# A norm's last power behind the stage boundary, stacks and bias set at other times, and an experts' end on three engines

## The chip, the core and the metric

The kernel runs on one core of a Trainium2 chip. A core has TensorE (in the profile PE, its weight loads PEld), VectorE (DVE), ScalarE (ACT), GpSimd (POOL) and SyncE (SP), which here issues nearly all DMAs. SBUF is the on-chip memory, PSUM the memory that TensorE writes. The metric is the device time of one execution in microseconds; the median of several runs counts.

## The reference

The kernel computes eight residual layers on a batch of 8 sequences of 256 tokens with 128 channels, all in float32. Cut to what matters:

```python
x = x + state_space(layernorm(x))       # selective scan, 16 states
x = x + lora_ffn(layernorm(x))          # top-1 of 8 LoRA experts over one ffn, then + wo_b
x = x + long_conv(layernorm(x))         # convolution over 256 positions, own norm with gamma, beta
x = x + lora_ffn(layernorm(x))
x = x + attention(layernorm(x))         # 16 heads of 8, rotary, output bias b_out
x = x + ffn_block(layernorm(x))         # see below
x = x + attention(layernorm(x))         # 16 heads of 8, masked, output bias bo
x = x + ffn_block(layernorm(x))

def layernorm(x):                       # no gain, no shift
    return (x - mean(x)) / sqrt(var(x) + 1e-5)

def ffn_block(x):
    y = ln(x + mha_over_batch(x), g1, be1)
    return ln(y + top1_of_8_experts(y), g2, be2)     # ln with gain g2 and shift be2
```

## The kernel before, in words

The 2048 tokens lie in SBUF as 16 tiles of 128 tokens (partitions) by 128 channels: `m.x` is the residual, `m.xn` the normed copy. Four tiles are a group, so there are 4 groups (`GROUPS`), and nearly every step goes group by group. After the setup and the first norm the network is a row of stages: `state_space`, `lora_ffn`, `long_conv`, `lora_ffn`, `attention` (attention 1), `batch_attention`, `experts` (the first experts), `attention` (attention 2), `batch_attention`, `experts`. Each stage is one block: every engine has its own program in it, the programs wait for each other by semaphores, and at the end of a block all engines wait for each other before any starts the next.

The norm between two layers is split over a boundary. At the end of a stage VectorE takes statistics of each finished group of `m.x` (`group_stats`, L273 to L281: four `bn_stats`, four `bn_aggr`, the negated mean, the variance plus epsilon). GpSimd raises the latter to the power -0.5 (`group_power`, L288), which is `m.rstd`. At the head of the next stage VectorE subtracts and scales all 16 tiles (`normed_group`, L324), TensorE turns them (`turn_group`, L333), ScalarE copies them to SBUF (`copy_group`, L340). `normed_group` waits for nothing, since all four powers lie ahead of the boundary.

In `attention` the queries and keys are kept as three bfloat16 parts each. VectorE makes the parts of batches 0 and 1 itself (L1421 to L1440), with GpSimd's help for the rest (L1579, L1583); GpSimd makes those of the other batches (`split_parts`, L1547 to L1565). SyncE writes the parts to DRAM (`puts`) and reads them back as stacks (`gets`, `q_stack`, `k_stack`); TensorE multiplies stack by stack. GpSimd sets the three slots of the stacks before use (`clear_stack`, L1569, L1570), the first at the head of its program, the other two after its work for batches 0 and 1; the first `gets` of a slot waits for that. The output bias is added to the whole of `m.x` in one GpSimd instruction (L1595) between the splits of batches 2 and 3; VectorE's `add(b)` of a batch's result waits for it. `add(b)` comes three steps of the batch loop after batch b's scores begin.

In `long_conv` GpSimd builds the matrix `flip` at its head (L948, L950); TensorE's first products (L969) need it and the first normed group.

At the end of `experts` each token's result is fetched by DMA, TensorE adds the residual `y` to it in PSUM (`summed`, L2106), and a second norm with gain `m_rows[3]` and shift `m_rows[4]` (the shift is added to `m.x` beforehand, L2247) forms the new `m.x`: VectorE takes statistics of a group of `summed`, GpSimd the power, and VectorE does the rest in `finish(g)`, four instructions (x - mean) * gain (L2258), four `m.x` += that * rstd (L2263), one group behind the statistics. In the first experts (`out is None`) the statistics of `m.x` for the next stage follow at once, and GpSimd takes their powers after the first four. The second experts write the result out.

## Time and profile before

| | |
|---|---|
| median of 3 runs | 1288.92 us (1283.59 to 1290.24) |
| the profiled execution | 1292.3 us |
| its span, first to last instruction | 1291.0 us |
| TensorE busy | 945.5 us (73%) |
| VectorE busy | 771.8 us (60%) |
| GpSimd busy | 513.8 us (40%) |
| ScalarE busy | 462.3 us (36%) |
| mean granted clock of TensorE | 0.884 of full speed |

The busy shares are means over stages that differ much. A row of a timeline gives the start, the time to the end of the last of `x` instructions merged into it, the engine, the line of the code, the operation, output and input, and in brackets how long the engine had been idle before and what released it. A releaser such as PEq or POOLq is an engine's instruction queue; a stage boundary shows up as one.

### The profile page before, as it was taken

Reading aid. Unit: us, or ns where it says so; the run is one execution under the profiler, and the core shown is the slowest. Engines: PE = TensorE matmul, PEld = TensorE weight load, DVE = VectorE, ACT = ScalarE, POOL = GpSimd, SP = SyncE. Lnnn points to the kernel's source line nnn. Section 1 sums busy time; section 2 is a strip of 40 time slices with the busy share of each in tenths; the row PEclk is TensorE's granted clock in tenths of the full one; section 3 lists DMA queues with packets and bytes.
Section 4 is the critical chain, followed back from the end, with each engine's and each line's share of the span. In section 5 each row is a group of like instructions: output and inputs, shape, how many; then the busy total and the mean of one; then the engine's idle time right before and its main releaser. Section 6 shows DMA issues by size and latency. Waiting matters only on the chain. (4 is left out here: it accounts for less than half of the span.)

```text
span 1291.0 us, 17616 instructions
## 1 busy us (share of the span) xinstructions
PE 945.5 (73%) x5998; PEld 574.5 (44%) x5998; DVE 771.8 (60%) x1672; ACT 462.3 (36%) x884; POOL 513.8 (40%) x398
## 2 busy tenths in 40 slices
PE   1967797677698487568887894981478889695894
PEld 1322232222355345345554463970345566354782
DVE  4189956999324623676874775427545665577334
ACT  3243324333122221135555771210124445484120
POOL 3159940999304212763500213753611200202672
PEclk9968998898899789679999896995769999899897
DMA  5053004320270000434330301120523330001122
GB/s 212 4 212 114 16 1 146 119 81 1 76 185 2 1 1 1 120 90 123 78 87 2 131 2 47 45 61 11 142 68 92 96 100 3 1 1 34 39 49 74
DMA packets 68414, 85.99 MB, mean 67 GB/s; under 512 B 5504, under 2 KB 57704, under 8 KB 65640
## 3 DMA queue, kind: packets, MB, share of 16 engines
q1 hardware_dynamic: 65384, 78.84, 20.8%
q0 software_dynamic: 2944, 6.04, 1.8%
q8 instruction: 50, 0.82, 0.3%
q14 instruction: 36, 0.29, 0.1%
HBM read 65.30 MB, written 19.14 MB: 65 GB/s over the span
## 5 line engine op out<-in xcount | busy, mean ns | idle before, releaser
L1377 DVE TENSOR_REDUCE at_max<-psum 128x4 f32<-128x1024 f32 (+1 forms) x128 | 147.0, 1162 | 109.5 <-PE psum L1190 109.4
L288 POOL TENSOR_TENSOR ln_rstd<-ln_var_eps,minus_half 128x4 f32<-128x4 f32 x44 | 45.6, 1037 | 340.0 <-DVE ln_var_eps L281 340.0
L490 POOL TENSOR_TENSOR h_state<-h_state,c_rows 128x1024 f32<-128x1024 f32 x64 | 148.9, 2350 | 73.6 <-DVE h_state L560 73.6
L613 PE MATMUL psum<-h_state,ident 128*128 128x512 f32 x256 | 140.6, 684 | 51.1 <-POOL h_state L490 50.9
L1482 ACT ACTIVATE at_e<-psum 128x1024 f32<-128x1024 f32 (+1 forms) x128 | 122.7, 959 | 115.2 <-PE psum L1217 114.6
L560 DVE TENSOR_TENSOR_SCAN h_state<-psum,h_state 128x1024 f32<-128x1024 f32 x64 | 144.4, 2282 | 4.5
L737 ACT ACTIVATE psum<-delta,pack_early 128x1020 f32<-128x1020 f32 x64 | 71.4, 1115 | 132.3 <-DVE h_state L560 130.4
L613 PEld LDWEIGHTS psum<-h_state,ident 128*128 128x128 f32 x256 | 49.7, 209 | 131.3 <-POOL h_state L490 89.3
L1217 PE MATMUL psum<-at_q_stack,at_k_stack 128*128 128x256 bf16 (+1 forms) x512 | 81.6, 271 | 10.6 <-DVE at_max L1377 7.0
L1190 PE MATMUL psum<-at_k_stack,at_q_stack 96*128 96x256 bf16 (+1 forms) x512 | 86.0, 287 | 4.4 <-DMA at_k_stack<-at_k_parts 4.4
L1231 PE MATMUL psum<-at_e,at_v 128*32 128x256 f32 (+1 forms) x1024 | 78.1, 378 | 0.4 <-ACT at_v L1497 0.3
L333 PE MATMUL psum<-ident,x_norm 128*128 128x128 f32 x96 | 21.1, 370 | 72.8 <-DVE x_norm L324 72.8
L2121 ACT ACTIVATE ex_h_t<-psum 128x512 f32<-128x512 f32 x46 | 27.5, 597 | 128.0 <-PE psum L2038 128.0
L2038 PE MATMUL psum<-ex_x_tile_t,ex_w_tile 128*128 128x128 f32 x368 | 70.8, 316 | 0.0
L2295 POOL DMA_INDIRECT ex_x_sorted<-token_rows,ex_source x46 | 47.1, 1024 | 41.9 <-DVE ex_source L2201 28.5
L2038 PEld LDWEIGHTS psum<-ex_x_tile_t,ex_w_tile 128*128 128x128 f32 x368 | 59.5, 204 | 2.6
L2306 POOL DMA_INDIRECT by_token<-ex_o,ex_home x46 | 46.5, 1011 | 32.6 <-DVE ex_o L2252 24.7
L340 ACT ACTIVATE x_norm_t<-psum 128x512 f32<-128x512 f32 x24 | 14.1, 597 | 121.5 <-PE psum L333 121.5
L1217 PEld LDWEIGHTS psum<-at_q_stack,at_k_stack 128*128 128x128 bf16 x512 | 48.4, 100 | 18.9 <-DVE at_max L1377 8.4
L1190 PEld LDWEIGHTS psum<-at_k_stack,at_q_stack 96*128 96x128 bf16 x512 | 47.9, 105 | 18.5 <-issue 9.9
L552 DVE TENSOR_TENSOR h_state<-psum,x_norm 128x1024 f32<-128x1024 f32 x44 | 53.0, 1203 | 4.7 <-PE psum L604 4.6
L333 PEld LDWEIGHTS psum<-ident,x_norm 128*128 128x128 f32 x96 | 15.1, 189 | 85.1 <-DVE x_norm L324 79.6
(313 smaller groups left out, 2031.4 us busy)
## 6 DMA issues: line engine op xcount, KB each, us to landing
c_rows<-bc_rows_scratch SPq DMA_DIRECT2D x32, 512.0 KB, 3.8
at_k_parts<-at_qk_parts SPq DMA_DIRECT2D x48, 192.0 KB, 6.8
at_q_stack<-at_q_parts SPq DMA_DIRECT2D x48, 192.0 KB
at_k_stack<-at_k_parts SPq DMA_DIRECT2D x16, 576.0 KB
toeplitz<-kernel_scratch SPq DMA_DIRECT2D x8, 1024.0 KB, 11.0
b_rows<-bc_rows_scratch SPq DMA_DIRECT2D x10, 512.0 KB, 5.1
e_w<-in_m_w_dram SPq DMA_DIRECT2D x2, 2048.0 KB, 10.5
at_q_parts<-at_qk_parts SPq DMA_DIRECT2D x16, 192.0 KB, 3.9
```

Of the source, the lines that this page charges most:

```text
L490: nc.gpsimd.tensor_tensor(hs[:, unit % SLOTS, :], hs[:, unit % SLOTS, :], cs[:, row % ROWS_AHEAD, :], ALU.mult).then_inc(s["ss_hc"], 1)
L552: nc.vector.tensor_tensor(h, b_row, du[:, c, :], ALU.mult).then_inc(s["ss_dbu"], 1)
L560: nc.vector.tensor_tensor_scan(h, decay_of(unit), h, 0.0, ALU.mult, ALU.add).then_inc(s["ss_h"], 1)
L613: ins = nc.tensor.matmul(ps[:, 4 + 2 * c + q, :], m.ident[:], hs[:, unit % SLOTS, q * BANK:(q + 1) * BANK], start=False, stop=False, skip_ ...
L737: nc.scalar.activation(decay_of(unit).rearrange("p (b t) -> p b t", b=HB)[:, :, 1:], delta[:, c, :].rearrange("p (b t) -> p b t", b=HB)[:, ...
L1190: ins = nc.tensor.matmul(bank[:, g, 0:key_end[i]], q_stack[0:MAXROW, r, h, i * P:(i + 1) * P], k_stack[0:MAXROW, r, h, 0:key_end[i]], star ...
L1217: ins = nc.tensor.matmul(bank[:, g, lo:], k_stack[:, r, h, i * P:(i + 1) * P], q_stack[:, r, h, lo:], start=(g == 0 and not MASKED), stop= ...
L1231: ins = nc.tensor.matmul(ps[32 * g:32 * g + 32, OB, region + lo:region + SEQ], v[:, b % 2, i, first:first + 32], e[:, s % 2, i, g, lo:], s ...
L1377: nc.vector.tensor_reduce(mx[:, i, GS * j:GS * j + GS], slot_heads(("sq", s, i))[:, :, 0:key_end[i]], AX.X, ALU.max).then_inc(k["mx"], 1)
L1482: nc.scalar.activation(e[:, s % 2, i, :, lo:], slot_heads(unit)[:, :, lo:], ACT.Exp, scale=SCALE).then_inc(k["ex"], 1)
L2038: ins = nc.tensor.matmul(bank, w1[:, i % 2, f * P:(f + 1) * P], xt[:, i % 2, :], start=False, stop=True, skip_group_check=True)
L2295: nc.gpsimd.indirect_dma_start(xs[:, i % AHEAD, :], None, e.rows, bass.IndirectOffsetOnAxis(ap=source[:, i:i + 1], axis=0))\
```

## The change

It has four parts.

1. The power of the fourth group of a norm is left out at the end of the stage and done by `last_power` as GpSimd's first instruction in the next stage; `normed_group` of the fourth group waits for it there. That touches seven boundaries: into both `lora_ffn`, `long_conv`, both `attention` and both `batch_attention`.
2. In `attention` GpSimd waits until all four groups are normed before it sets the first slot of the stacks.
3. The output bias of `attention` is added in eight instructions, one for each batch. Pieces 0 to 4 follow the splits of batches 3 to 7, the last three come after them; `add(b)` waits for piece b.
4. In the first experts, `finish` is split: GpSimd also computes the shift -mean * rstd, ScalarE forms summed * rstd + shift, GpSimd multiplies by the gain, and VectorE adds the group to `m.x` in one instruction, two groups behind the statistics. The second experts' end stays as it was.

`group_shift` and `group_scale_by_act`, which part 4 calls, exist before:

```python
def group_shift(nc, pool, m, g, power, shift):
    ...
    pool.wait_ge(power, g + 1)
    nc.gpsimd.tensor_tensor(m.shift[:, tiles], m.nmean[:, tiles], m.rstd[:, tiles], ALU.mult).then_inc(shift, 1)

def group_scale_by_act(nc, act, m, dst, src, g, shift, done):
    act.wait_ge(shift, g + 1)
    for t in range(g * GT, (g + 1) * GT):
        ins = nc.scalar.activation(dst[:, t, :], src[:, t, :], ACT.Identity, scale=m.rstd[:, t:t + 1],
                                   bias=m.shift[:, t:t + 1])
    ins.then_inc(done, 1)
```

The diff, without the lists of semaphore names; its pieces belong to, in this order, the helpers, `state_space`, `lora_ffn`, `long_conv`, `attention`, `batch_attention` and `experts`:

```diff
 
-def normed_group(nc, m, g, normed):
-
+def last_power(nc, m, power):
+
+    tiles = slice((GROUPS - 1) * GT, GROUPS * GT)
+    nc.gpsimd.tensor_tensor(m.rstd[:, tiles], m.ve[:, tiles], m.mhalf[:, tiles], ALU.pow).then_inc(power, 1)
+
+
+def normed_group(nc, dve, m, g, power, normed):
+
+    if g == GROUPS - 1:
+        dve.wait_ge(power, 1)
     for t in range(g * GT, (g + 1) * GT):
...
                                 spread_b(half, ahead)
-                    for g in range(2 * half, 2 * half + 2):
+                    for g in range(2 * half, min(2 * half + 2, GROUPS - 1)):
                         group_power(nc, pool, m, g, s["ss_stats"], s["ss_power"])
...
             def _(pool):
+                last_power(nc, m, k["lp"])
                 nc.gpsimd.iota(order[:], [[-1, EXP]], base=EXP, channel_multiplier=0,
...
                                         .to_broadcast([P, TILES, DIM]), ALU.add).then_inc(k["order"], 1)
-                for g in range(GROUPS):
+                for g in range(GROUPS - 1):
                     group_power(nc, pool, m, g, k["stats"], k["power"])
...
                 for g in range(GROUPS):
-                    normed_group(nc, m, g, k["xn"])
+                    normed_group(nc, dve, m, g, k["lp"], k["xn"])
                 dve.wait_ge(k["lt"], 1)
...
             def _(pool):
+                last_power(nc, m, k["lc_lp"])
                 nc.gpsimd.memset(flip[:], 0.0).then_inc(k["lc_zero"], 1)
...
                     group_shift(nc, pool, m, g, k["lc_pow"], k["lc_shift"])
-                for g in range(GROUPS):
+                for g in range(GROUPS - 1):
                     group_power(nc, pool, m, g, k["lc_xstats"], k["lc_xpow"])
...
                 for g in range(GROUPS):
-                    normed_group(nc, m, g, k["lc_normed"])
+                    normed_group(nc, dve, m, g, k["lc_lp"], k["lc_normed"])
                 nc.vector.memset(back[:, TILES:, :], 0.0).then_inc(k["lc_fz"], 1)
...
                     dve.wait_ge(k["out"], b + 1)
-                    dve.wait_ge(k["bias"], 1)
+                    dve.wait_ge(k["bias"], b + 1)
                     xs = m.x[:, 2 * b:2 * b + 2, :]
...
                 for g in range(GROUPS):
-                    normed_group(nc, m, g, k["xn"])
+                    normed_group(nc, dve, m, g, k["lp"], k["xn"])
                 for b in range(2):
...
+                last_power(nc, m, k["lp"])
+                pool.wait_ge(k["xn"], GROUPS)
                 clear_stack(0)
...
-                nc.gpsimd.tensor_tensor(m.x[:], m.x[:], a.bo[:].rearrange("p (a d) -> p a d", a=1)
-                                        .to_broadcast([P, TILES, DIM]), ALU.add).then_inc(k["bias"], 1)
+                def add_bias(b):
+                    nc.gpsimd.tensor_tensor(m.x[:, KT * b:KT * (b + 1), :], m.x[:, KT * b:KT * (b + 1), :],
+                                            a.bo[:].rearrange("p (a d) -> p a d", a=1).to_broadcast([P, KT, DIM]), ALU.add)\
+                        .then_inc(k["bias"], 1)
+
                 for b in range(3, BATCH):
                     split_parts(b)
-                for g in range(GROUPS):
+                    add_bias(b - 3)
+                for b in range(BATCH - 3, BATCH):
+                    add_bias(b)
+                for g in range(GROUPS - 1):
                     group_power(nc, pool, m, g, k["stats"], k["power"])
...
                 for g in range(GROUPS):
-                    normed_group(nc, m, g, k["xn"])
+                    normed_group(nc, dve, m, g, k["lp"], k["xn"])
                 nc.vector.tensor_tensor(kb[:], w.head_rows[:], w.m_bqkv[:, 1:2].to_broadcast([P, MH]),
...
             def _(pool):
+                last_power(nc, m, k["lp"])
                 for g in range(GROUPS):
...
                                          ACT.Relu).then_inc(k["rl"], 1)
+                if out is None:
+                    for g in range(GROUPS):
+                        group_scale_by_act(nc, act, m, moe, summed, g, k["sh"], k["cn"])
...
+                    if out is None:
+                        tiles = slice(g * GT, (g + 1) * GT)
+                        dve.wait_ge(k["gm"], g + 1)
+                        nc.vector.tensor_tensor(m.x[:, tiles, :], m.x[:, tiles, :], moe[:, tiles, :], ALU.add)\
+                            .then_inc(k["formed"], 1)
+                        residual_stats(nc, dve, m, g, k["stats"], k["formed"], g + 1)
+                        return
                     dve.wait_ge(k["pw"], g + 1)
...
                     ins.then_inc(k["formed"], 1)
-                    if out is None:
-                        residual_stats(nc, dve, m, g, k["stats"], k["formed"], g + 1)
                 dve.wait_ge(k["order"], 2 + GROUPS)
-                for g in range(GROUPS):
-                    dve.wait_ge(k["sum"], g + 1)
-                    group_stats(nc, dve, m, summed, g, k["nn"])
-                    if g:
-                        finish(g - 1)
-                finish(GROUPS - 1)
+                lag = 2 if out is None else 1
+                for g in range(GROUPS + lag):
+                    if g < GROUPS:
+                        dve.wait_ge(k["sum"], g + 1)
+                        group_stats(nc, dve, m, summed, g, k["nn"])
+                    if g >= lag:
+                        finish(g - lag)
...
                         gather(i + AHEAD)
+                def gain(g):
+                    tiles = slice(g * GT, (g + 1) * GT)
+                    pool.wait_ge(k["cn"], g + 1)
+                    nc.gpsimd.tensor_tensor(moe[:, tiles, :], moe[:, tiles, :], w.m_rows[:, 3:4, :]
+                                            .to_broadcast([P, GT, DIM]), ALU.mult).then_inc(k["gm"], 1)
+
                 for g in range(GROUPS):
                     group_power(nc, pool, m, g, k["nn"], k["pw"])
+                    if out is None:
+                        group_shift(nc, pool, m, g, k["pw"], k["sh"])
+                        if g:
+                            gain(g - 1)
                 if out is None:
-                    for g in range(GROUPS):
+                    gain(GROUPS - 1)
+                    for g in range(GROUPS - 1):
                         group_power(nc, pool, m, g, k["stats"], k["power"])
```

## Rows read from the trace of the kernel before

**Rows 1.** The page's first two lines: the span, and the busy time of each engine.

```profile
span 1291.0 us, 17616 instructions
...
PE 945.5 (73%) x5998; PEld 574.5 (44%) x5998; DVE 771.8 (60%) x1672; ACT 462.3 (36%) x884; POOL 513.8 (40%) x398
```

**Rows 2.** One tile, the norm's power: instructions by line, nanoseconds min/median/max.

```profile
L324 DVE TENSOR_SCALAR x_norm<-x_res,ln_mean_var,ln_rstd x112: 328/341/1900, 342.7 to 1115.5; 128x128 f32<-128x128 f32 x112
L288 POOL TENSOR_TENSOR ln_rstd<-ln_var_eps,minus_half x44: 1002/1007/1379, 17.3 to 1281.2; 128x4 f32<-128x4 f32 x44
L1885 ACT ACTIVATE x_norm<-psum,ln_shift,ln_rstd x32: 447/460/512, 768.7 to 1178.2; 128x128 f32<-128x128 f32 x32
...
L303 POOL TENSOR_TENSOR ln_shift<-ln_minus_mean,ln_rstd x8: 198/200/476, 18.4 to 445.3; 128x4 f32<-128x4 f32 x8
```

**Rows 3.** Timeline, second feed-forward to first attention: start, us, engine, line, idle before.

```profile
510.93 0.16 DVE L281 TENSOR_SCALAR ln_var_eps<-ln_mean_var 128x4 f32<-128x4 f32 x1
511.17 1.01 POOL L288 TENSOR_TENSOR ln_rstd<-ln_var_eps,minus_half 128x4 f32<-128x4 f32 x1 [2.56 <-DVE ln_var_eps L281]
512.49 1.80 POOL L1569 MEMSET at_q_stack<- 128x2048 f32 x1 [0.31 <-POOLq L764]
512.53 6.86 DVE L324 TENSOR_SCALAR x_norm<-x_res,ln_mean_var,ln_rstd 128x128 f32<-128x128 f32 x16 [1.44 <-PEq L764]
514.23 1.95 POOL L1570 MEMSET at_k_stack<- 128x2048 f32 x1
...
516.38 0.72 PEld L333 LDWEIGHTS psum<-ident,x_norm 128*128 128x128 f32 x4 [7.80 <-DVE x_norm L324]
...
522.85 1.79 DVE L1432 TENSOR_TENSOR at_qk_parts<-at_raw 128x512 bf16<-128x512 f32 x1
524.75 0.69 DVE L1436 TENSOR_TENSOR at_qk_parts<-at_qk,at_qk_parts 128x512 bf16<-128x512 f32 x1
```

**Rows 4.** Timeline of the start of the second feed-forward, VectorE.

```profile
453.91 4.19 DVE L324 TENSOR_SCALAR x_norm<-x_res,ln_mean_var,ln_rstd 128x128 f32<-128x128 f32 x16 [1.44 <-PEq L942]
```

**Rows 5.** Timeline of the start of the long convolution.

```profile
402.54 0.29 POOL L950 TENSOR_SCALAR_AFFINE_SELECT lc_flip<-lc_flip 128x128 f32<-128x128 f32 x1
...
403.58 5.37 PE L969 MATMUL psum<-x_norm,lc_flip 128*128 128x512 f32 x8 [5.11 <-DVE x_norm L324]
```

**Rows 6.** Timeline of the first experts' end and the start of attention 2.

```profile
871.96 0.89 DVE L273 BATCH_NORM_STATS2 ln_stats<-psum 128x6 f32<-128x128 f32 x4 [7.40 <-PE psum L2106]
...
875.08 1.12 DVE L2258 SCALAR_TENSOR_TENSOR x_norm<-psum,ln_mean_var,pack_rows_late 128x128 f32<-128x128 f32 x4
...
876.24 1.14 DVE L2263 SCALAR_TENSOR_TENSOR x_res<-x_norm,ln_rstd,x_res 128x128 f32<-128x128 f32 x4
...
893.17 0.16 DVE L281 TENSOR_SCALAR ln_var_eps<-ln_mean_var 128x4 f32<-128x4 f32 x1
...
898.51 1.80 POOL L1569 MEMSET at_q_stack<- 128x2048 f32 x1 [4.09 <-POOLq L1991]
898.55 6.87 DVE L324 TENSOR_SCALAR x_norm<-x_res,ln_mean_var,ln_rstd 128x128 f32<-128x128 f32 x16 [5.22 <-PEq L1991]
```

**Rows 7.** Timeline of the start of attention 2.

```profile
907.97 1.16 POOL L1583 TENSOR_TENSOR at_qk_rest<-at_qk,at_qk_parts 128x512 f32<-128x512 f32 x1 [5.56 <-DVE at_qk L1427]
...
909.71 0.69 DVE L1440 TENSOR_TENSOR at_qk_parts<-at_qk_rest,at_qk_parts 128x512 bf16<-128x512 f32 x1
```

**Rows 8.** Timeline of the long convolution's end: a power beside VectorE's work.

```profile
439.16 1.01 POOL L288 TENSOR_TENSOR ln_rstd<-ln_var_eps,minus_half 128x4 f32<-128x4 f32 x1 [0.18 <-DVE ln_var_eps L281]
439.24 0.69 DVE L1046 TENSOR_TENSOR lc_y<-lc_y,pack_rows_early 128x512 f32<-128x512 f32 x1 [0.17 <-ACT lc_y L310]
439.97 0.69 DVE L1049 TENSOR_TENSOR x_res<-x_res,lc_y 128x512 f32<-128x512 f32 x1
```

**Rows 9.** GpSimd in attention 1 by line: busy us, mean ns, idle before.

```profile
L1547 POOL TENSOR_TENSOR at_raw<-at_raw,pack_late 128x512 f32<-128x512 f32 x12 | 15.2, 1270 | 43.7 <-ACT at_raw L1466 43.7
...
L1595 POOL TENSOR_TENSOR x_res<-x_res,pack_rows_late 128x2048 f32<-128x2048 f32 x1 | 4.5, 4509 | 0.0
```

More of the change, by code:

```diff
@@ L757, in lora_ffn @@
         h = sb("h", [P, 2, FT, BANK])
-        k = sems(nc, own, "xn xtp xt order g lc dc lt st hot ht dt hp h o x stats power", f"{name}_")
+        k = sems(nc, own, "lp xn xtp xt order g lc dc lt st hot ht dt hp h o x stats power", f"{name}_")
         ps = m.ps
@@ L936, in long_conv @@
         k = sems(nc, own, "lc_zero lc_fz lc_flip lc_bp lc_back lc_ud lc_hp lc_hc lc_yp lc_y lc_tp lc_tc lc_st lc_stats lc_pow lc_shift "
-                          "lc_xn lc_gain lc_beta lc_x lc_xstats lc_xpow lc_normed")
+                          "lc_xn lc_gain lc_beta lc_x lc_xstats lc_xpow lc_normed lc_lp")
         ps = m.ps
@@ L1127, in attention @@
         o_heads, ont, on = spare[:, 0:2 * SEQ], spare[:, 2 * SEQ:3 * SEQ], m.xn[:, 6:6 + KT, :]
-        k = sems(nc, own, "xn xtp xt stats power qp qe kp ke vp ve rot full p0 p1 rest p2 put0 put1 got0 got1 got2 zero vz bias sq mx ms0 ms1 "
+        k = sems(nc, own, "lp xn xtp xt stats power qp qe kp ke vp ve rot full p0 p1 rest p2 put0 put1 got0 got1 got2 zero vz bias sq mx ms0 ms1 "
                           "mtp0 mtp1 mc0 mc1 maxed0 maxed1 clear st ex pv oc to rs nm tu tc out xa", f"{name}_")
@@ L1622, in batch_attention @@
         y = m.xn
-        k = sems(nc, own, "xn xtp xt qp kp qe ke kb xc sc vp ve mx nb ex rc nr tp tc pv oe pr st pw sh nn yt rs", f"{name}_")
+        k = sems(nc, own, "lp xn xtp xt qp kp qe ke kb xc sc vp ve mx nb ex rc nr tp tc pv oe pr st pw sh nn yt rs", f"{name}_")
         ps = m.ps
@@ L1979, in experts @@
         k = sems(nc, own, "bl bz bc order tokens blank gl lc lg yt yc st cnt sorted ids yrow slot plc inv holds src hf home xp xc wc hid rl od oc "
-                          "f0 f1 f2 f3 sum nn pw cn formed out stats power", f"{name}_")
+                          "f0 f1 f2 f3 sum nn pw sh cn gm formed out stats power", f"{name}_")
         fetched = [k[f"f{g}"] for g in range(GROUPS)]
```

## The prediction

> **What bounds the kernel now.** I read the page first [rows 1]: 1291.0 us of span, TensorE busy 73% of it, VectorE 60%, GpSimd 40%. No engine is full, so time must lie in places where one engine waits for another, and the stage boundaries are the first place to look, because eleven stages follow the setup one by one and at each every engine waits for the last one. Second, the view of one tile, the norm's power [rows 2]: 44 instructions of 1.007 us each, all on GpSimd, and the 112 subtract-and-scale instructions that read their result take 0.341 us in the middle and 1.900 at most. Third, the timeline at a boundary [rows 3]. VectorE's last statistics instruction of the second feed-forward ends at 511.09 (510.93 + 0.16), the fourth group's power runs 511.17 to 512.18, and only then do the next stage's first instructions start: GpSimd at 512.49, VectorE at 512.53. So the power stands alone on the path for 512.18 - 511.09 = 1.09 us. The same pair of rows stands at six of the seven boundaries that the change touches; the seventh is the end of the first experts.
>
> The same view shows a second thing: attention's 16 norm instructions take 6.86 us [rows 3], the same 16 in a feed-forward 4.19 [rows 4]. Beside the 6.86 run two GpSimd memsets of the stacks, 1.80 and 1.95 us, and TensorE gets its first group only at 516.38.
>
> Fourth, the first experts' end [rows 6]: one chain on VectorE from 871.96 to 893.33, in which the eight finishing instructions of a group are 1.12 + 1.14 us, then a power to 894.42 and then nothing on any engine until 898.51. GpSimd's own row puts 4.09 us of idle to its own queue, where the other boundary has 0.31 [rows 3].
>
> **Part 1, the power behind the boundary.** The last power goes to the head of GpSimd's program in the next stage; VectorE waits for it only before its 13th norm instruction. Removed: 1.09 us at a boundary. Added: one wait on VectorE, which has 12 instructions of the group of 16 in 4.19 us before it, 3.1 us, against a power of 1.01, so the cover is 2.1 us. Queued behind the power on GpSimd: the feed-forwards' index row (used much later), the batch attentions' copies (which wait for TensorE and ScalarE anyway), and in the long convolution the two instructions that build the flip matrix. Five boundaries give 1.09 in full (into the first and second feed-forward, attention 1 and both batch attentions): 5.45 us. In the long convolution the flip is finished at 402.83 and TensorE starts at 403.58, 0.75 later [rows 5]. The stage starts 1.09 earlier and the flip comes 1.01 later within it, so it ends near 402.75, a start costs some 0.15 to 0.2, and TensorE begins near 402.95: 0.6 us.
>
> What the trace does not show is a norm instruction beside a power. Bounds: at the lower end the power costs VectorE nothing; at the upper it blocks VectorE for all its 1.01 us, as the memset did (0.04 us after a memset of 1.80, the norm row stretched [rows 3]). The nearest row of a power beside a VectorE instruction is [rows 8]: two 128x512 instructions with both inputs in SBUF start 0.08 and 0.81 us after the power's start and take 0.69 us both, their plain time, and the power its plain 1.01. The two-input class is one that GpSimd work of this size does hold up (1.79 against 0.69 for like instructions in [rows 3]), so a power seems to hold the memory only briefly. I take nothing; seven boundaries at 0.95 keep the other end, 6.6 us.
>
> This is also where a rule speaks against the change. The Trainium skill, "SBUF — State Buffer", section "SBUF: two separate sides", has VectorE and GpSimd share a pair of ports under an exclusive lock that the first comer keeps for the whole instruction. The trace agrees for the memsets and disagrees for the power in [rows 8]. By the rule the sum below would be 9.1 us, by the rows it is 15.7.
>
> **Part 2, the stacks set later.** GpSimd now waits for all four normed groups before its first memset. VectorE's 6.86 becomes 4.19: TensorE starts 2.67 us sooner. No transfer is issued by these steps; SyncE's loads of the stacks wait for them, but also for the split parts, which come out of GpSimd's work that stands behind the memsets in its program, so the memsets are never the later of the two. That work is the price. Counted from VectorE's start t, the memsets now run from t+4.2 to t+8.0. In attention 1 GpSimd's and VectorE's first halves of the split stood at 522.85 = t+10.3 and are now wanted at t+7.65. GpSimd is late by 0.4, but VectorE's 1.79 us instruction, which stood behind GpSimd's, falls to 0.69 beside a memset, and the next step (524.75 = t+12.2) comes near t+9.5 [rows 3]: the 2.67 pass whole. In attention 2 the rest (1.16 us) began at 907.97 = t+9.4, would be wanted at t+6.75, and finds GpSimd busy to t+8.05; the last part starts near t+9.3 where it stood at 909.71 = t+11.15 [rows 6, 7]: 1.85 us. From there the transfers, the first scores and the batch loop follow these parts, so both shift whole. Bounds: 0.5 and 2.67 for each.
>
> **Part 3, the bias in eight pieces.** One instruction of 4.51 us becomes eight of 4.51 / 8 = 0.56. GpSimd waits 43.7 us for ScalarE between its batches in attention 1 [rows 9], which hides the five pieces in the loop; the other three come after the last batch's work. VectorE's addition of batch b waits for piece b, which stands three batches ahead. The old instruction held the fourth batch's parts up, but those are wanted a batch later. I take nothing; ends: 4.51 gained twice, or five pieces twice on the path, 5.6 lost.
>
> **Part 4, the first experts' end.** VectorE loses 1.12 + 1.14 a group and gets one addition of 0.69 (the like instruction in [rows 8]). ScalarE gets four of 0.46 a group, GpSimd a shift of 0.20 [rows 2] and a multiplication by the gain, 4.51 / 4 = 1.13 by its nearest row [rows 9]. Statistics of a group are (875.08 - 871.96) / 2 = 1.56 us [rows 6]. Walked through: group 0's statistics end at 873.5, power and shift by 874.9, ScalarE by 876.7, gain by 877.9. VectorE has three groups' statistics by 876.7 and waits to 877.9; an addition with its statistics is 2.3, so 880.2; group 3's statistics 881.8; second addition 884.1. Group 3's power and shift by 883.1, the third gain by 884.3, third addition with statistics 886.6, fourth 888.9. GpSimd has the fourth gain by 886.1 and three powers, with some collisions on the memory, by 889.3. It was done at 894.42: 5.1 us. The 4.09 quiet us are kept whole, since one boundary shows them and nothing in them can be told apart; ends: they vanish (9 us in all), or GpSimd's gain takes so long that only the 1.09 are left.
>
> **Sum.** 5.45 + 0.6 + 2.67 + 1.85 + 5.1 = 15.7 us. The profiled execution took 1292.3 (span 1291.0), so 1276.6 for it; the median of the runs is 1288.92, 3.4 less, and I predict for that: 1273.2 us. About 0.5%, 6.4 us, is what a measurement of this kernel can tell from no change.
>
> **The rivals.**
>
> *The power is not hidden.* VectorE's norm instructions stand behind it at all seven boundaries, as behind the memsets: 6.6 back, 1279.8 us. For it: the stretched rows of [rows 3]. Against it: [rows 8]. The Trainium skill's rule named above would make it so. Chance 0.16.
>
> *GpSimd becomes the bound of the experts' end.* It has 4 powers, 4 shifts, 4 gains and 3 powers there; if gains and additions keep each other off the memory, some 4 us of the 5.1 are lost: 1277.2. Chance 0.09.
>
> *The attentions' start is hidden anyway*, by the transfers that come before the first scores: 4.5 back, 1277.7. Against it: those transfers start from the split parts. Chance 0.05.
>
> *Slower: the bias pieces in the batch loop.* Place: right behind each batch's split on GpSimd, beside VectorE's splitting of the maxima. If a piece costs its 0.56 and holds up two of VectorE's small instructions by 1.1 each (1.79 - 0.69), it is 2.8 us, ten times 28: 1301 us. It decides from 2.2 us a piece on, when all the gain and 0.5% are gone. Against it: the 43.7 idle us. Chance 0.03.
>
> *No change to speak of:* the first two rivals together, 1283.7. Chance 0.03.
>
> **How the numbers follow.** The forecast keeps 0.64. It gives faster nearly always; the first rival, 0.7% under the median before, three times in four; the second and third nine in ten: 0.87 faster. Same: 0.03 and what the rivals and the forecast lose to scatter, 0.10. Slower 0.03. The range starts at 1265 (the quiet stretch gone, 3.9 more; attention 2 whole, 0.8; one of the two bias bounds at most) and ends at 1283, past the first rival and short of both together.
>
> **What would show it.** In the profile after: VectorE's first norm instruction 0.35 us after the last statistics at six boundaries (1.44 idle now), 16 of them in about 4.2 us in the attentions, the power 1.0 to 1.4 us beside them; TensorE's first flip 0.6 us nearer; VectorE's chain in the experts some 17 us long instead of 21.4 with the 4 quiet us after it. Wrong if the first norm instructions take over 1 us each, if the batch loops lengthen, or if the quiet stretch changes.

## The result and the profile after

The changed kernel takes 1271.9 us in the median (1268.9 to 1276.8, four runs) against 1288.05 us: a ratio of 0.988, 95% interval 0.984 to 0.993. A second set of runs beside the experiments gave 0.9878 (0.9854 to 0.9902). Forecast were 1273.2 us, the likeliest case. The profiled execution has a span of 1272.8 us against 1291.0 [rows 1], 18.2 us less, two more than the medians say.

The view of the tile `ln_rstd` (by instruction: nanoseconds minimum/median/maximum) answers [rows 2]:

```profile
L332 DVE TENSOR_SCALAR x_norm<-x_res,ln_mean_var,ln_rstd x112: 334/342/732, 341.6 to 1095.8; 128x128 f32<-128x128 f32 x112
L288 POOL TENSOR_TENSOR ln_rstd<-ln_var_eps,minus_half x37: 1002/1008/1417, 17.2 to 1262.9; 128x4 f32<-128x4 f32 x37
...
L324 POOL TENSOR_TENSOR ln_rstd<-ln_var_eps,minus_half x7: 1007/1008/1008, 341.6 to 1091.2; 128x4 f32<-128x4 f32 x7
```

Seven powers moved (L324), each still 1.008 us, and the 112 norm instructions (L332) keep their median of 0.342 while their maximum falls from 1.900 to 0.732 us. None is held up by a power: the twelve that stand before the wait take 3.16 or 3.17 us at each of the seven boundaries, and the 0.732 stands in a batch attention, where GpSimd's copies run beside the last instructions and where the kernel before has 0.734. The timeline from the second feed-forward to attention 1 answers [rows 3]:

```profile
509.88 0.16 DVE L281 TENSOR_SCALAR ln_var_eps<-ln_mean_var 128x4 f32<-128x4 f32 x1
510.34 1.01 POOL L324 TENSOR_TENSOR ln_rstd<-ln_var_eps,minus_half 128x4 f32<-128x4 f32 x1 [2.79 <-POOLq L772]
510.36 4.19 DVE L332 TENSOR_SCALAR x_norm<-x_res,ln_mean_var,ln_rstd 128x128 f32<-128x128 f32 x16 [0.32 <-PEq L772]
...
511.53 0.66 PE L341 MATMUL psum<-ident,x_norm 128*128 128x128 f32 x4 [3.81 <-DVE x_norm L332]
...
514.61 1.80 POOL L1579 MEMSET at_q_stack<- 128x2048 f32 x1 [3.26 <-DVE x_norm L332]
...
516.35 1.81 POOL L1580 MEMSET at_k_stack<- 128x2048 f32 x1
...
519.98 0.69 DVE L1446 TENSOR_TENSOR at_qk_parts<-at_qk,at_qk_parts 128x512 bf16<-128x512 f32 x1 [1.16 <-POOL at_qk L1591]
...
521.79 0.69 DVE L1450 TENSOR_TENSOR at_qk_parts<-at_qk_rest,at_qk_parts 128x512 bf16<-128x512 f32 x1 [1.11 <-POOL at_qk_rest L1595]
```

VectorE's idle before its first norm instruction is 0.32 us (1.44 before), the power runs beside it, all 16 take 4.19 us (6.86 before), and the memsets stand behind them. The second part of batch 0 (L1446) comes 9.62 us after the stage's start, where it was 12.2. The start of the long convolution answers [rows 5]:

```profile
401.43 0.16 DVE L281 TENSOR_SCALAR ln_var_eps<-ln_mean_var 128x4 f32<-128x4 f32 x1
401.89 1.01 POOL L324 TENSOR_TENSOR ln_rstd<-ln_var_eps,minus_half 128x4 f32<-128x4 f32 x1 [2.79 <-POOLq L772]
401.91 4.19 DVE L332 TENSOR_SCALAR x_norm<-x_res,ln_mean_var,ln_rstd 128x128 f32<-128x128 f32 x16 [0.32 <-PEq L772]
402.85 0.32 POOL L958 MEMSET lc_flip<- 128x128 f32 x1
403.32 0.37 POOL L960 TENSOR_SCALAR_AFFINE_SELECT lc_flip<-lc_flip 128x128 f32<-128x128 f32 x1
...
403.75 2.93 PE L979 MATMUL psum<-x_norm,lc_flip 128*128 128x512 f32 x3 [4.48 <-POOL lc_flip L960]
```

TensorE now waits for the flip matrix, as forecast. And the end of the first experts, which answers [rows 6]:

```profile
864.34 0.89 DVE L273 BATCH_NORM_STATS2 ln_stats<-psum 128x6 f32<-128x128 f32 x4 [7.27 <-PE psum L2125]
...
868.96 1.26 POOL L2341 TENSOR_TENSOR x_norm<-x_norm,pack_rows_late 128x512 f32<-128x512 f32 x1
869.02 1.22 DVE L280 TENSOR_SCALAR ln_minus_mean<-ln_mean_var 128x4 f32<-128x4 f32 x1
870.16 0.16 DVE L281 TENSOR_SCALAR ln_var_eps<-ln_mean_var 128x4 f32<-128x4 f32 x1
870.26 0.69 DVE L2281 TENSOR_TENSOR x_res<-x_res,x_norm 128x512 f32<-128x512 f32 x1
870.40 1.42 POOL L288 TENSOR_TENSOR ln_rstd<-ln_var_eps,minus_half 128x4 f32<-128x4 f32 x1 [0.17 <-DVE ln_var_eps L281]
...
879.64 2.96 POOL L288 TENSOR_TENSOR ln_rstd<-ln_var_eps,minus_half 128x4 f32<-128x4 f32 x3
...
882.18 0.16 DVE L281 TENSOR_SCALAR ln_var_eps<-ln_mean_var 128x4 f32<-128x4 f32 x1
886.72 1.01 POOL L324 TENSOR_TENSOR ln_rstd<-ln_var_eps,minus_half 128x4 f32<-128x4 f32 x1 [4.12 <-POOLq L2010]
886.74 4.19 DVE L332 TENSOR_SCALAR x_norm<-x_res,ln_mean_var,ln_rstd 128x128 f32<-128x128 f32 x16 [4.39 <-PEq L2010]
```

VectorE's chain, first statistics to last, takes 18.0 us (864.34 to 882.34) instead of 21.4, and then again no engine works for 4.1 us. From the first statistics to the next stage's first instruction it is 22.38 us, where before had 26.55 (871.96 to 898.51 [rows 6]). Call this the *experts' boundary*: it is the length that the experiments below compare. A second execution of the changed kernel, profiled beside the experiments, has 21.73 us:

```profile
864.23 0.89 DVE L273 BATCH_NORM_STATS2 ln_stats<-psum 128x6 f32<-128x128 f32 x4 [7.28 <-PE psum L2125]
...
885.96 1.01 POOL L324 TENSOR_TENSOR ln_rstd<-ln_var_eps,minus_half 128x4 f32<-128x4 f32 x1 [4.11 <-POOLq L2010]
```

So differences of some 0.6 us at this boundary are those of single executions.

### The profile page after: what moved, and what is told of

Read it like the earlier page. It is cut to its first block and busy times, and to the rows that moved or that the text cites. A ratio compares the mean times of both kernels' runs of the same rounds, so it can differ in the third digit from the quotient of the medians.

```text
span 1272.8 us, 17637 instructions
## 1 busy us (share of the span) xinstructions
PE 943.5 (74%) x5998; PEld 571.8 (45%) x5998; DVE 761.3 (60%) x1644; ACT 468.9 (37%) x900; POOL 522.9 (41%) x420
## 5 line engine op out<-in xcount | busy, mean ns | idle before, releaser
L288 POOL TENSOR_TENSOR ln_rstd<-ln_var_eps,minus_half 128x4 f32<-128x4 f32 x37 | 39.3, 1063 | 283.5 <-DVE ln_var_eps L281 283.5
L1861 ACT ACTIVATE ba_probs<-psum,ba_neg_max 128x128 f32<-128x128 f32 x128 | 45.4, 369 | 20.1 <-DVE ba_neg_max L1778 19.8
L2067 PE MATMUL psum<-e_w,ex_h_t 128*128 x368 | 51.3, 283 | 0.0
```

The costliest lines, as they stand in the source:

```text
L2067: ins = nc.tensor.matmul(ps[:, OUT + i % 2, 0:DIM], ht[:, i % 2, f, :], e.w2[:, bass.ds(ex, 1), f, :].rearrange("p a d -> p (a d)"), start ...
```

## The experiments

Each kernel was timed in five rounds beside the kernel before. The theory was the prediction's sum; its rivals were the ones named there, and a new question came up with the trace above: from what do the quiet 4.1 us count?

**Part 1 alone**, on the kernel before; the first line stands at the head of GpSimd's program in each next stage:

```diff
+                last_power(nc, m, k["lp"])
...
-                for g in range(GROUPS):
+                for g in range(GROUPS - 1):
                     group_power(nc, pool, m, g, k["stats"], k["power"])
```

> Part 1 alone on the kernel before: the fourth group's power opens the next stage's GpSimd program, the rest is as before. Forecast's terms: five boundaries at 1.09 us and 0.6 in the long convolution, 6.05 us, plus the boundary after the first experts, where two theories of the quiet stretch part. If the 4.1 quiet us count from the last instruction of the whole stage (VectorE's statistics, 893.33 in the trace of before), that boundary gives 1.09: 7.1 us in all, 1281 us. If they count from GpSimd's own last instruction (its third residual power ended at 890.63), the next stage begins near 894.75 instead of 898.51, 3.8 us: 9.8 in all, 1278 us, and VectorE's idle there falls from 5.22 to about 1.4 us. Rival, the power blocks VectorE: the first norm instruction of a stage takes over 1 us and the time stays within 2 us of 1288.

Measured: 0.991 (0.989 to 0.993) of the kernel before, 11.7 us less (9.2 to 14.3). The 9.8 us of the second theory lie in that interval, the 7.1 of the first do not. The timeline at the end of the first experts:

```profile
868.68 0.89 DVE L273 BATCH_NORM_STATS2 ln_stats<-psum 128x6 f32<-128x128 f32 x4 [7.41 <-PE psum L2118]
...
886.33 1.01 POOL L288 TENSOR_TENSOR ln_rstd<-ln_var_eps,minus_half 128x4 f32<-128x4 f32 x1 [0.81 <-DVE ln_var_eps L281]
...
889.89 0.16 DVE L281 TENSOR_SCALAR ln_var_eps<-ln_mean_var 128x4 f32<-128x4 f32 x1
891.45 1.01 POOL L324 TENSOR_TENSOR ln_rstd<-ln_var_eps,minus_half 128x4 f32<-128x4 f32 x1 [4.12 <-POOLq L2003]
891.47 6.93 DVE L332 TENSOR_SCALAR x_norm<-x_res,ln_mean_var,ln_rstd 128x128 f32<-128x128 f32 x16 [1.42 <-PEq L2003]
```

GpSimd's last power ends at 887.34, and 4.11 us later the next stage begins, though VectorE worked until 890.05 in between; VectorE's idle is 1.42 us, not 5.22. So the quiet time counts from GpSimd's own last instruction, and part 1 alone shortens the experts' boundary to 22.77 us, by 3.8. The 6.93 us of the norm beside the memsets show that without part 2 the attention's start stays as slow as before.

**Part 2 alone**, on the kernel before:

```diff
+                pool.wait_ge(k["xn"], GROUPS)
                 clear_stack(0)
```

> Part 2 alone on the kernel before: GpSimd waits for all four normed groups before it sets the stacks; powers, bias and experts' end as before. Forecast: VectorE's 16 norm instructions take 4.2 us instead of 6.86 in both attentions, 2.67 us gained in attention 1 and 1.85 in attention 2, 4.5 in all: 1283.5 us. Rival, the start is hidden by transfers or GpSimd's later work takes it back: the norm rows fall to 4.2 us, but the third part of the first batch is no nearer to the stage's start than the 12.2 and 11.15 us of before, and the time stays at 1288.

Measured: 0.997 (0.9953 to 0.9987), 3.9 us less (1.7 to 6.1). The norm takes 4.19 us in both attentions. The third part of batch 0 stands 12.44 us behind attention 1's first norm instruction (14.02 before, 11.43 in the changed kernel) and 9.08 in attention 2 (11.16 and 9.08). In the kernel before it was this row of attention 1:

```profile
526.55 0.69 DVE L1440 TENSOR_TENSOR at_qk_parts<-at_qk_rest,at_qk_parts 128x512 bf16<-128x512 f32 x1 [1.11 <-POOL at_qk_rest L1583]
```

Why attention 1 gives only 1.6 here is seen in the windows over its first 10 us (columns: busy us of PE, PEld, DVE, ACT, POOL, then the granted clock), first this kernel, then the changed one:

```profile
510.96:520.96 10.00, 8.05 (x26) 6.22 (x27) 6.83 (x19) 2.15 (x4) 4.88 (x4) 0.52 0.00 0
```

```profile
510.36:520.36 10.00, 6.53 (x28) 4.63 (x28) 6.65 (x20) 2.29 (x4) 6.66 (x6) 0.83 0.00 0
```

TensorE was granted 0.52 of its speed, nearly its lower level of 1.2 GHz throughout, against 0.83 (0.66 over the first 10 us in the kernel before), and has more busy time for fewer instructions. Why it was granted less is open: one execution of this kernel was profiled. The code of attention 1 alone does not decide it: the changed kernel without part 4 (below), with the same attention, has 12.17 us for the third part and 0.66 over its first 10 us.

**Part 4 alone**, on the kernel before: the split of `finish` between the engines, with the powers of all four groups behind it.

> Part 4 alone on the kernel before: the first experts' end split between three engines, with all four residual powers still in that stage. In the profile after, VectorE's chain there took 18.0 us (864.34 to 882.34) against 21.4 before; with a fourth power of 1.1 us behind it the stage's start of statistics to the next stage's first instruction should be 18.0 + 1.1 + 4.1 = 23.2 us where before has 26.55: 3.4 us, 1284.6 us. The prediction's own working (VectorE 17 us) gives 4.0. Rival, GpSimd the bound: GpSimd still has gains and powers behind VectorE's last statistics, more than one power, and the gain falls to 1 us.

Measured: 0.9964 (0.995 to 0.9977), 4.6 us less (3.0 to 6.5); the experts' boundary is 22.68 us (875.63 to 898.31), 3.9 less, so the rival, which left 1 us, falls:

```profile
875.63 0.89 DVE L273 BATCH_NORM_STATS2 ln_stats<-psum 128x6 f32<-128x128 f32 x4 [7.22 <-PE psum L2112]
...
898.31 1.80 POOL L1575 MEMSET at_q_stack<- 128x2048 f32 x1 [4.09 <-POOLq L1997]
```

**One bias.** The changed kernel with one addition of the bias:

```diff
...
+                nc.gpsimd.tensor_tensor(m.x[:], m.x[:], a.bo[:].rearrange("p (a d) -> p a d", a=1)
+                                        .to_broadcast([P, TILES, DIM]), ALU.add).then_inc(k["bias"], 1)
                 for b in range(3, BATCH):
                     split_parts(b)
-                    add_bias(b - 3)
-                for b in range(BATCH - 3, BATCH):
-                    add_bias(b)
```

> The changed kernel with the attentions' bias as one instruction again, ahead of the fourth batch's split; all else as changed. Forecast (the pieces cost nothing and gain nothing): the time of the changed kernel, 1272 us, within 2 us. Rival, the pieces hold up VectorE in the batch loops: this kernel is faster than the changed one, by up to 28 us if the slower rival's price of 2.8 us a piece were right. Other end: the one instruction of 4.51 us in each attention was on the path, and this kernel is slower, near 1276 to 1281 us.

Measured: 1272.4 us, 0.985 (0.983 to 0.987), 0.3% under the changed kernel's ratio, with intervals that overlap. A piece takes 0.72 us on GpSimd in the changed kernel, not 0.56. One bias was tried again on the best kernel, below.

**The changed kernel without part 4.** `finish` as before, everything else as changed.

> The changed kernel with the first experts' end as it was before (VectorE does all eight finishing instructions of a group); parts 1 to 3 as changed. By the prediction's sum part 4 is worth 5.1 us with the fourth power's 1.1 in it, so 4.0 by itself: 1276 us. By the theory that the quiet stretch counts from GpSimd's own last instruction, part 1 alone already took 3.8 of that boundary (first statistics to the next stage: 26.55 us before, 22.77 with part 1 alone, 22.38 in the changed kernel), and part 4 is worth 0.4: 1272.4 us, the boundary again 22.8 us.

Measured: 1274.2 us, 0.988 (0.985 to 0.990): the changed kernel's own ratio. The experts' boundary is 22.62 us (864.87 to 887.49):

```profile
864.87 0.89 DVE L273 BATCH_NORM_STATS2 ln_stats<-psum 128x6 f32<-128x128 f32 x4 [7.11 <-PE psum L2125]
...
887.49 1.01 POOL L324 TENSOR_TENSOR ln_rstd<-ln_var_eps,minus_half 128x4 f32<-128x4 f32 x1 [4.12 <-POOLq L2010]
```

So with part 1 in place part 4 is worth 0.2 us of that boundary against the first execution of the changed kernel, 0.9 against the second, and nothing that the times can tell.

**Without the drain.** A block ends with a drain of GpSimd. The experts' blocks, the only ones whose ends show the long quiet time and the only stages behind the setup in which GpSimd issues DMAs (the indirect gathers and scatters), are closed without it:

```diff
-        with nc.Block() as block:
+        with nc.Block(no_gpsimd_drain=True) as block:
...
                     for g in range(GROUPS - 1):
                         group_power(nc, pool, m, g, k["stats"], k["power"])
+                    pool.wait_ge(k["power"], GROUPS - 1)
```

> The changed kernel with the experts' blocks closed without GpSimd's own drain; GpSimd waits on its three residual powers' semaphore instead. If the 4.12 quiet us after the first experts are this drain, they fall to the 0.3 of the other boundaries: 3.8 us, 1268 us, and VectorE's idle there from 4.39 to 0.6 at most. If they are something else (the loading of the next stage's program, the landing of the last scattered rows), the boundary and the time stay: 1272 us. The end of the second experts gains nothing by either, since the output's last transfer ends behind GpSimd.

Measured: 1269.6 us, 0.984 (0.981 to 0.987). Its timeline:

```profile
880.41 2.96 POOL L288 TENSOR_TENSOR ln_rstd<-ln_var_eps,minus_half 128x4 f32<-128x4 f32 x3
...
882.94 0.16 DVE L281 TENSOR_SCALAR ln_var_eps<-ln_mean_var 128x4 f32<-128x4 f32 x1
883.79 1.01 POOL L324 TENSOR_TENSOR ln_rstd<-ln_var_eps,minus_half 128x4 f32<-128x4 f32 x1 [0.43 <-POOLq L2010]
```

The quiet time is gone: GpSimd idles 0.43 us instead of 4.12, and the experts' boundary is 18.68 us (865.11 to 883.79). VectorE idles 0.71 us, a little over the expected 0.6, since GpSimd ends 0.25 us behind it.

The drain itself is in the trace, as an instruction of GpSimd's queue (by line: nanoseconds minimum/median/maximum, first and last start). First the changed kernel, at the ends of the two experts and of the two attentions, then this kernel, at the ends of the two attentions:

```profile
L2010 POOLq DRAIN  x2: 4879/5566/6252, 880.2 to 1262.9; - x2
...
L1267 POOLq DRAIN  x2: 1109/1110/1111, 686.3 to 1072.7; - x2
```

```profile
L1267 POOLq DRAIN  x2: 1109/2997/4885, 687.4 to 1070.3; - x2
```

In the changed kernel the first experts' drain lasts until 886.45, 3.85 us past the end of GpSimd's last power; an attention's drain, 1.11 us, ends 0.07 us behind that stage's last power. Without the experts' drain it is the one at the end of attention 2 that takes 4.88 us, though attention 2 issues no DMA on GpSimd. So the time is not saved but put off to GpSimd's next drain, and there it costs nothing: GpSimd is done with attention 2 some 17 us before VectorE (its last power ends at 1071.39, VectorE's last statistics at 1088.48).

**Without the drain and without part 4.**

> No drain in the experts and no part 4, parts 1 to 3 as changed. With the drain gone the next stage waits for VectorE's last statistics alone, 21.2 us after the first ones, plus 0.35: 21.6 us for the boundary. Against the kernel without the drain (18.3 + 0.3 = 18.6 us) that is 3.0 us more, near 1271 us: part 4's price with its cover gone. Rival, part 4 worth nothing in itself: the same time as without the drain, 1268.

Measured: 1271.4 us, 0.986 (0.983 to 0.989), and 21.68 us for the experts' boundary (864.40 to 886.08):

```profile
864.40 0.89 DVE L273 BATCH_NORM_STATS2 ln_stats<-psum 128x6 f32<-128x128 f32 x4 [7.24 <-PE psum L2125]
...
886.08 1.01 POOL L324 TENSOR_TENSOR ln_rstd<-ln_var_eps,minus_half 128x4 f32<-128x4 f32 x1 [3.09 <-POOLq L2010]
```

Part 4 is worth 3.0 us once VectorE's chain is what the stage waits for; the times agree in sign but can't tell 3 us.

**Five powers** at the head of each of the seven stages, four of them into a tile that nobody reads:

```diff
+    for n in range(4):
+        nc.gpsimd.tensor_tensor(m.shift[:, n * GT:(n + 1) * GT], m.ve[:, tiles], m.mhalf[:, tiles], ALU.pow)
     nc.gpsimd.tensor_tensor(m.rstd[:, tiles], m.ve[:, tiles], m.mhalf[:, tiles], ALU.pow).then_inc(power, 1)
```

> The changed kernel with five powers instead of one at the head of the seven stages; the four added ones come first and write numbers that nobody reads. The cover of 2.1 us is then overrun: five powers end 4.95 us after the stage's start, the 13th norm instruction could start at 3.14, so VectorE waits 1.8 us before it, and the flip matrix of the long convolution comes 3.9 us later. If a norm instruction runs freely beside a power, the first twelve still take 3.1 us, and the time is 1272 + 3.9 plus up to six times 1.8: 1276 to 1287 us. Rival, a power holds VectorE off the memory: the first norm instruction is stretched past 1 us, the 16 take over 8 us, and the time passes 1295 us.

Measured: 1285.1 us, 0.995 (0.993 to 0.998). The timeline at the first feed-forward:

```profile
341.66 4.08 POOL L325 TENSOR_TENSOR ln_shift<-ln_var_eps,minus_half 128x4 f32<-128x4 f32 x4 [0.69 <-POOLq L452]
341.68 3.17 DVE L334 TENSOR_SCALAR x_norm<-x_res,ln_mean_var,ln_rstd 128x128 f32<-128x128 f32 x12 [0.33 <-PEq L452]
...
345.72 1.00 POOL L326 TENSOR_TENSOR ln_rstd<-ln_var_eps,minus_half 128x4 f32<-128x4 f32 x1
...
346.76 1.11 DVE L334 TENSOR_SCALAR x_norm<-x_res,ln_mean_var,ln_rstd 128x128 f32<-128x128 f32 x4 [1.91 <-POOL ln_rstd L326]
```

Four powers on end leave the twelve norm instructions beside them at 3.17 us, so the cover is as long as worked out, and the 13th waits 1.91 us, here and at the other six. In the long convolution TensorE starts 6.02 us after the last statistics, 3.86 later than in the changed kernel, behind the flip matrix. What is late comes from these waits; VectorE's instructions beside the powers keep their time.

**The changed kernel again, and a best one.** The best kernel has no drain in the experts and builds the flip matrix first:

```diff
-                last_power(nc, m, k["lc_lp"])
                 nc.gpsimd.memset(flip[:], 0.0).then_inc(k["lc_zero"], 1)
...
+                last_power(nc, m, k["lc_lp"])
```

> The changed kernel itself, again, as the yardstick for the two runs beside it. If the first result holds, 0.988 of the kernel before; the sum of the three parts' own gains (11.7, 3.9 and 4.6 us) less the 3.4 us that parts 1 and 4 both take at one boundary would be 16.8 us, 0.987.

> The changed kernel without GpSimd's drain in the experts, and with the long convolution's flip matrix built ahead of the power. The drain is 3.7 us by the boundary's rows (22.38 to 18.68). The flip matrix: TensorE's first instruction of the long convolution stood 1.35 us after the stage's first in the kernel before and 1.84 in the changed one; with the flip first it should be 1.35 again, 0.5 us, while the power then ends 1.8 us after the stage's start and stays under the cover of 3.1. Together 4.2 us less than the changed kernel, 0.33%: near 0.985 of the kernel before. Rival, the gain is given back later in attention 2, whose transfers start sooner but need the same channels: the two boundaries' rows as said and the time that of the changed kernel.

> The kernel of the run before it, with the attentions' bias as one instruction again. If the eight pieces neither cost nor gain, the same time within the interval, and the two attentions' spans within 1.5 us of each other. If the pieces hold VectorE up in the batch loops this kernel is the faster one, by 1 us or more in each attention; if the one instruction of 4.51 us was on the path, the slower one.

Measured: the changed kernel 1273.9 us, 0.9878 (0.9854 to 0.9902); the best 1269.6 us, 0.9841 (0.9817 to 0.9865); the best with one bias 1272.0 us, 0.9871 (0.9848 to 0.9894). The best kernel's experts' boundary is 18.06 us (861.30 to 879.36), and the long convolution begins so:

```profile
399.11 0.21 POOL L957 MEMSET lc_flip<- 128x128 f32 x1 [2.77 <-POOLq L772]
399.15 4.28 DVE L332 TENSOR_SCALAR x_norm<-x_res,ln_mean_var,ln_rstd 128x128 f32<-128x128 f32 x16 [0.32 <-PEq L772]
399.46 0.29 POOL L959 TENSOR_SCALAR_AFFINE_SELECT lc_flip<-lc_flip 128x128 f32<-128x128 f32 x1
399.74 1.07 POOL L324 TENSOR_TENSOR ln_rstd<-ln_var_eps,minus_half 128x4 f32<-128x4 f32 x1
...
400.49 5.37 PE L979 MATMUL psum<-x_norm,lc_flip 128*128 128x512 f32 x8 [3.99 <-DVE x_norm L332]
```

TensorE starts 1.38 us after the stage and waits for the first normed group again. The best kernel is 4.3 us under the changed one by the medians, what its rows add up to (3.7 at the experts' boundary, from 21.73 in the changed kernel beside it, and 0.5 in the long convolution); the two intervals overlap by 0.1%. Nothing is given back in attention 2: from its first norm instruction to its last statistics it takes 204.7 us, 205.0 in the changed kernel. One bias is slower than eight pieces here by 0.3% and was faster by as much above. Its attention 1 takes 193.6 us against 193.2 with pieces, its attention 2 202.9 against 204.7, more apart than the 1.5 us expected and against the sign of the times. The pieces make no difference that these runs can tell.

## Why the prediction came out right, and where its working did not

**Part 1, the power hidden (5.45 + 0.6).** Right. At four of the five boundaries VectorE's idle falls from 1.44 to 0.32 or 0.33 us; at the fifth, into the second batch attention, from 1.73, which is 1.44 in the execution of part 4 alone, where the code of that boundary is the same. At 1.12 each this is 5.6. In the long convolution TensorE starts 2.16 us after the last statistics (401.59 to 403.75) where it was 2.79 (400.79 to 403.58): 0.63. The last statistics of the kernel before are this row:

```profile
400.63 0.16 DVE L281 TENSOR_SCALAR ln_var_eps<-ln_mean_var 128x4 f32<-128x4 f32 x1
```

**The rival that the power blocks VectorE** falls by the rows of L332 and by the five powers. The rule that the Trainium skill's page "SBUF — State Buffer" gives in its section "SBUF: two separate sides", a lock that whichever starts first holds for the whole instruction, would have put each first norm instruction behind the power if that instruction needs the shared ports; the trace shows 0.34 us for it. For GpSimd's memsets (6.93 us for the norm in part 1 alone) and its gain multiplication (under part 4) the trace agrees with the rule.

**Part 2 (2.67 + 1.85).** Right in size: the third part of batch 0 comes 2.59 us nearer to the start in attention 1 (14.02 to 11.43) and 2.08 in attention 2 (11.16 to 9.08; part 4 alone, with the code of before there, has 11.68). The time of part 2 alone, 1.7 to 6.1 us, holds the 4.5, so the rival that the transfers hide the attentions' start falls too.

**Part 3 (0).** Right as far as the runs can tell: opposite signs of 0.3% in two comparisons, and from the first norm instruction to the last statistics the attentions take 193.8 and 204.1 us with eight pieces, 193.6 and 205.3 with one. The price of a piece was too low, 0.72 us against 0.56, and made no difference. With 28 us the slower rival would have shown in both.

**Part 4 (5.1): near in size, but the gain is not part 4's.** The experts' boundary lost 4.17 us in the first execution of the changed kernel and 4.82 in the second. The 0.3 to 0.9 us that are missing lie in VectorE's chain: it takes 18.0 and 17.4 us and not 17, because a 0.17 us instruction (L280) is stretched where a gain multiplication runs beside it (to 1.03 to 1.22 us at three places in the first execution, to 0.40 and 1.03 at two in the second), and the gain takes 1.26 to 1.45 instead of 1.13.

The larger matter is "the 4.09 quiet us are kept whole". Their length was kept, but they are a drain whose end counts from GpSimd's last instruction, and it can run beside VectorE. In the kernel before GpSimd's last power stood behind VectorE's last instruction and exposed all of it. Part 1 took that power away, GpSimd's last power was then the third group's, and 2.7 us of the drain went under VectorE's last group: that, and not the three engines, gave the 3.8 us. Part 4 shortens VectorE's chain by 3.4 us and has GpSimd work until 0.3 us after it, so what it saves on VectorE it exposes of the drain. GpSimd, not VectorE, ends last (882.60 against 882.34), as it did in the prediction's walk (889.3 against 888.9); of the 4 us that the rival would take, that gains and additions keep each other off the memory, 0.3 to 0.9 show. Each part alone gives 3.8 to 3.9 at this boundary, both together 4.2 to 4.8. By the prediction part 1's share of the 5.1 was the 1.09 of the power.

The sum was 15.7 us. The rows give 5.6 + 0.6 + 2.6 + 2.1 + 4.2 = 15.1, or 15.7 with the second execution's boundary, and the two timings 16.1 and 15.1. The sum was right because the boundary was costed as a whole, with part 1 and part 4 in one walk. That is luck as far as the quiet time goes: the two parts' shares were wrong, and a forecast for part 1 alone would have missed 2.7 us here. The profiled executions differ by more, 18.2, but whole stages of single executions scatter by several us: from the first norm instruction to the last statistics attention 2 takes 210.6 us in the trace of before and 207.2 in that of part 4 alone, which runs the same code there, and attention 1 195.2 and 199.6.

## What to carry to other kernels

Ask of a quiet stretch at a boundary not only how long it is but which engine's end starts it: if one engine's closing work can run under another's, moving a 1 us instruction off that engine can be worth several (3.8 us here). Such work need not be done at that boundary at all: left out there, it came due at a later one, where it was covered. When two parts of a change shorten the same boundary, cost them together and then each alone, or the credit goes to the wrong one. A result that only the last quarter of the next stage's first step needs can be worked out behind the boundary, as long as nothing that this stage needs first (the flip matrix) is queued behind it.

## What the runs showed of the hardware

- The drain at the end of a block in which GpSimd issued 46 indirect DMAs keeps GpSimd quiet for 4.09 to 4.12 us from its last instruction, whether that came 2.7 us before VectorE's last one or behind it; without the drain it is 0.43 us. In blocks without such DMAs the same quiet time was 0.31 us [rows 3]. Where the drain was left out, the next block's took 4.88 us instead of 1.11, so the time hangs on what GpSimd had done before and not on the block that ends. The indirect DMAs are what sets the experts apart; what the drain waits for no run shows.
- What GpSimd does decides whether VectorE is held up: beside a power of 128x4 elements (1.0 us) norm instructions keep 0.34 us, even with four powers on end; beside the gain multiplication of 128x512 elements an instruction of 0.17 us took 1.03 to 1.22.
- The other way round the order decides. A power that starts while VectorE's two-input addition of 128x512 is running takes 1.38 to 1.42 us (five in the changed kernel's trace), one that starts before such an addition keeps its 1.01 and leaves the addition its 0.69 [rows 8].
